# Splitting the store of a Gram tile: its high part moves one tile later in the queue

## The diff under test

Before, each own tile's low and high part are stored one behind the other when its last chunk has been transformed. After the change only the low part is stored there; the high part is stored 12 loads later, behind the load that goes into the place of the next (odd) tile's last chunk. For the last own tile (6) both stores stay together at the end. Sizes, buffers and the waits of the other engines stay as they are.

```diff
-                def keep(n):
+                def keep_low(n):
 
                     sp.wait_ge(dc_low, n + 1)
-                    to = kept.ap()[TILE_ORDER[n]]
-                    sp.dma_start(to[:, :, 1, :], low).then_inc(low_stored, 16)
-                    sp.dma_start(to[:, :, 0, :], high_of(n)).then_inc(high_stored, 16)
+                    sp.dma_start(kept.ap()[TILE_ORDER[n]][:, :, 1, :], low).then_inc(low_stored, 16)
+
+                def keep_high(n):
+
+                    sp.wait_ge(dc_high, n + 1)
+                    sp.dma_start(kept.ap()[TILE_ORDER[n]][:, :, 0, :], high_of(n)).then_inc(high_stored, 16)
 ...
                     sp.dma_start(xring[:, i % XRING],
                                  x_gram[TILE_ORDER[i // CHUNKS], CHUNK_ORDER[i % CHUNKS]]).then_inc(x_in[i % XRING], 16)
-                    if i >= XRING and (i - XRING) % (2 * CHUNKS) == CHUNKS - 1:
-                        keep((i - XRING) // CHUNKS)
+                    done, last = divmod(i - XRING, CHUNKS)
+                    if i >= XRING and last == CHUNKS - 1:
+                        if done % 2:
+                            keep_high(done - 1)
+                        else:
+                            keep_low(done)
 ...
-                keep(TILES - 2)
+                keep_low(TILES - 2)
+                keep_high(TILES - 2)
```

## The computation

```python
def layer(x, w_proj, fft_filter):                  # P = 8
    g = x.reshape(B, 32, C // 32, H, W)            # group norm, eps 1e-5
    n = ((g - mean(g)) / sqrt(var(g) + eps)).reshape(x.shape)
    y = einsum('oc,bchw->bohw', w_proj, n)
    yp = y.reshape(b, c, H // P, P, W // P, P).transpose(0, 1, 2, 4, 3, 5)
    yp = irfft2(rfft2(yp) * fft_filter, s=(P, P))  # each 8x8 patch by itself
    return x + yp.transpose(0, 1, 2, 4, 3, 5).reshape(b, c, H, W)
x = layer(x, L0_w_proj, L0_filter)
x = layer(x, L1_w_proj, L1_filter)
```

## The kernel as it stood

| what | value |
|---|---|
| median of 3 runs (lowest) | 672.2 us (669.64) |
| profiled execution: time, span | 667.42 us, 665.5 us |
| TensorE, VectorE, ScalarE busy over the span | 87%, 67%, 57% |
| bytes moved, mean rate | 151.17 MB, 227 GB/s |
| low-part stores issued (core 0) | at 60.8, 144.2, 226.8 and 310.3 us |
| low-part stores: issue to landing | median 14.7 us, at most 14.8 |
| ScalarE writes the last high values (its DC slot) of tile 1 and of tile 2 | at 104.62 and 143.25 us |
| DMA rate, 72 to 84 us, both parts of tile 0 in flight | 271 GB/s |
| all eight stores of both parts: issue to landing | median 20.1 us |

### One profiled run, no edit

The page is one execution under the profiler, slowest core; times in us unless marked ns, Lnnn a source line. Parts: engine busy times, 40 slices in busy tenths (PEclk is TensorE's granted clock), DMA queues, the critical chain, the costliest instruction groups (busy, mean ns, idle before and its releaser), DMA issues. The chain is left out here.

```text
span 665.5 us, 15486 instructions; the slowest of 8 cores (656.6 to 665.5 us)
## 1 busy us (share of the span) xinstructions
PE 581.7 (87%) x6385; PEld 522.5 (79%) x6385; DVE 443.8 (67%) x980; ACT 376.4 (57%) x685; POOL 114.0 (17%) x100
## 2 busy tenths in 40 slices
PE   3197969999799997999999799799899998499983
PEld 3197969999799997999998588577799496188551
DVE  0275847988578884788889698698349737308551
ACT  5685455683656845668350390057655855355854
POOL 0240510604206042060437200000000000000000
PEclk9599979999899997999999799799899999699997
DMA  8779995499954999447966599999856899999928
GB/s 266 242 211 280 271 261 185 145 277 276 260 185 154 280 264 279 167 136 233 278 175 153 106 226 232 246 268 190 176 203 227 270 241 191 290 264 198 349 106 325
DMA packets 192877, 151.17 MB, mean 227 GB/s; under 512 B 167572, under 2 KB 172456, under 8 KB 191528
## 3 DMA queue, kind: packets, MB, share of 16 engines
q1 hardware_dynamic: 191672, 148.50, 84.9%
q10 hardware_dynamic: 1136, 1.68, 0.8%
HBM read 68.33 MB, written 56.68 MB: 188 GB/s over the span
## 5 line engine op out<-in xcount | busy, mean ns | idle before, releaser
L462 PE MATMUL ps<-region,big 128*128 128x128 f32 x1392 | 167.6, 285 | 17.1 <-DVE high_low L605 13.4
L462 PEld LDWEIGHTS ps<-region,big 128*128 128x128 f32 x1392 | 165.5, 200 | 18.1 <-issue 17.8
L1183 DVE STREAM_TRANSPOSE big<-big 128x1024 f32<-128x1024 f32 x48 | 94.9, 2091 | 82.3 <-ACT big L848 82.3
L364 ACT ACTIVATE region<-big 128x1024 f16<-128x1024 f32 x96 | 100.5, 1047 | 24.7 <-DMA big<-x_gram 24.6
L975 PEld LDWEIGHTS ps<-region,high_low 128*128 128x128 f16 x1280 | 107.4, 99 | 6.7 <-issue 4.6
L975 PE MATMUL ps<-region,high_low 128*128 128x192 f16 x1280 | 109.4, 249 | 2.0 <-DMA high_low<-kept 1.7
L515 PE MATMUL ps<-region,high_low 128*128 128x64 f16 x512 | 98.6, 193 | 0.1
L651 DVE SCALAR_TENSOR_TENSOR region<-ps,tscale,region 128x512 f32<-128x512 f32 x119 | 86.9, 747 | 16.9 <-PE ps L522 16.0
L848 ACT COPY big<-ps 128x384 f32<-128x384 f32 x128 | 60.8, 479 | 48.0 <-PE ps L975 47.9
L992 PE MATMUL ps<-big,inv_sb 32*64 32x512 f32 x768 | 53.5, 618 | 12.6 <-ACT big L860 10.0
L387 ACT ACTIVATE big<-ps 128x504 f16<-128x504 f32 x88 | 50.0, 588 | 25.3 <-PE ps L462 24.3
(11 more groups left out here) (204 smaller groups left out, 874.8 us busy)
## 6 DMA issues: line engine op xcount, KB each, us to landing
big<-x_gram SPq DMA_DIRECT2D x96, 512.0 KB, 6.4
kept<-high_low SPq DMA_DIRECT2D x8, 3072.0 KB, 20.1
out<-big SPq DMA_DIRECT2D x32, 512.0 KB, 6.8
out<-wts SPq DMA_DIRECT2D x16, 512.0 KB, 6.7
pre_turned<-high_low SPq DMA_DIRECT2D x4, 1536.0 KB, 20.1
high_low<-pre_turned SPq DMA_DIRECT2D x4, 1536.0 KB, 7.5
big<-by_frequency SPq DMA_DIRECT2D x1, 3264.0 KB, 16.5
big<-by_frequency SPq DMA_DIRECT2D x3, 768.0 KB, 19.0
```

What stands on the lines that cost most here:

```text
L364: act.activation(junk[:, i % 2, :], xring[:, i % XRING].rearrange("p q n -> p (q n)"), ACT.Square, accum_out=ssq[:, t % 2, c:c + 1]).then_ ...
L462: mm = pe.matmul(psD[b % 4][:, P * q:P * (q + 1)], xring[:, i % XRING, 4 * (b % 2) + q, :], fwd_sb[:] if b < unscaled(t) else fwd_scale[:, ...
L1183: dve.transpose(v, v).then_inc(turned, 1)
```

## On the chip

Faster: a run takes 2.7% less time than it did.

| | before | after |
|---|---|---|
| median of four runs (lowest) | 670.92 us (666.98) | 659.96 us (650.2) |
| profiled execution: time, span | 667.42, 665.5 us | 650.2, 648.4 us |
| low store of tile 0 to low store of tile 6, core 0 | 60.80 to 310.33: 249.5 us | 58.94 to 289.57: 230.6 us |
| granted clock, 60 to 290 us, core 0 | 0.96 | 1.00 |

The ratio is 0.973, with a 95% interval of 0.9678 to 0.9782: faster by 2.7%, about 18 us.

The account below looks back on a forecast made before the run. TensorE was taken to bound the Gram stage except for ScalarE's waits for late chunks in odd tiles. Of at most 17.9 us, 16.5 would go with nothing added: 672.2 - 16.5 = 655.7 us, range 651 to 662.

Parts of the forecast that it names:

- the stall that was to go: Gram stage, odd tiles 1, 3 and 5: ScalarE waits for an input chunk, 14.5 of 17.9 us, 5.90 in tile 1.
- The store holds SyncE, so the load is issued late: SyncE's queue: the high store holds it 10.52 us, so the load behind is issued at 72.13, landing about 18 us later.
- 16.5 us of at most 17.9: Gram stage: all ScalarE waits for input chunks total 17.9 us, the most that can go; 16.5 us was expected.
- The bound: Gram stage: three tile pairs take 249.5 us; six tiles at undisturbed tile 2's 38.6 us take 231.6 us.
- about 2 us for tile 1: TensorE after tile 1's stall: a granted clock of 0.57 for some 6 us costs about 2 us more.
- the high store lands near 118 us: Odd tile's moments: store moved to about 103 us, 3.1 MB taking 11.6 us at 271 GB/s, behind two loads.
- slack until 121.76: Even tile's evictions: ScalarE asks for the high buffer at 118.30 us but needs it only by its third eviction.
- The rival: Moved high store takes 25 us, holding the even tile some 7 us, three times: about 677 us; slower by over 2%, 0.02.
- Nothing added elsewhere: Rest of the kernel: no time added, since TensorE's work and the later stages are untouched.

## Review

### Why the prediction was right, and where its steps were off

The prediction was 655.7 us with a range of 651 to 662 us, and faster by over 2% at 0.80; measured were a median of 659.96 us and a ratio of 0.973, where 655.7 of 672.2 us would be 0.975. The direction, the stall that was to go and nearly the size of the gain were right; the reason given for the stall was right in its cause, the high part's store ahead of the loads, and wrong in how the store delays them. That the median lies within the range is luck: the four executions took 650.20, 650.31, 669.61 and 672.67 us, so it stands between two pairs, and the two fastest lie just below the range.

**The main cause.** Before the change, load 26 (the third chunk of tile 2, the first load behind the stores of tile 0) stood in the queue behind 3.1 MB of the high part's store and landed at 90.4 us, 5.9 us after ScalarE asked for it in tile 1. The same happened in tiles 3 and 5, with waits of 4.2 and 4.5 us. With the store moved behind the next tile's last load, it landed at 76.3 us on the same core, and ScalarE's three waits of 14.6 us in all vanished. From the low store of tile 0 to that of tile 6 this core took 230.6 us instead of 249.5 us, 18.9 us less; over the eight cores it is 13.5 to 18.9 us.

**"The store holds SyncE, so the load is issued late": this reason was wrong.** With the changed order, but the load held back to 70.1 us, it landed after 5.1 us, at 75.2 us, and no stall came back; SyncE was held 12.46 us after the change too, and no wait for a chunk followed. What counts is the bytes ahead. With the high store one load behind the low store, load 26 was on time and load 27, right behind the store, came late: 9.1 us of stalls stayed on core 0, and the kernel took 669.12 us where that chip's kernel before took 673.88 and the one with the late load 661.85. With half the store left in its old place the load landed at 81.9 us, before the 84.5 us at which it is wanted, and the kernel was as fast as the changed one (666.85 against 667.09 us on one chip). The Trainium skill, page "DMA: Bandwidth & Descriptors", section "Queues, rings and completion order", states that on each DMA engine descriptors are consumed in ring order; the landings at 75, 82 and 90 us with none, half and all of the store ahead agree. No run put the store in another engine's queue, so how much of the delay is the order in the queue, and how much the store's use of the same DMA engines, is open.

**The size of the gain, 16.5 us of at most 17.9.** The bound came from six tiles at the 38.6 us of tile 2. It was slightly low for core 0, on which it was read: odd tiles, once undisturbed, take 38.2 to 38.5 us. The kernel's time goes by its slowest core, and that one went from 665.5 to 648.4 us, 17.1 us less. On core 0 ScalarE's waits are 14.6 of the 18.9 us. Most of the rest is the clock after a stall: TensorE idles, then works at 0.57 for 6 us, with 5.04 us of work in it, so an estimate is 5.04 x 0.43 = 2.2 us in tile 1; on another chip a stretch of 4 us right after the stall stood at 0.50, which is the lower of TensorE's two levels, 1.2 GHz of 2.4. The prediction had about 2 us for tile 1.

**The forecast that the high store lands near 118 us, with slack until 121.76.** The prediction set the store at 103 us, its time before the change, though the tile before it was to end earlier; it was issued at 94.8 us, and ScalarE asked earlier as well. The step that missed is the duration: 18.1 to 18.3 us to landing on the slowest core (16.5 to 16.8 on core 0) rather than the 15 foreseen, so ScalarE waited up to 7.2 us for it. But about 4.3 us of that it had waited for the scale before the change, and 0.7 us of tile 2 is what remained. The rival, a store of 25 us that holds the even tile by 7 us, did not come about: the moved store is behind two loads, not behind another 3.1 MB; tile 6's, which still stands behind its low store, took 26.4 us. The place is nearly free: without the three stores a kernel took 661.39 us, where one with them in the new place took 661.85 us on the same chip.

**"Nothing added elsewhere".** That holds on the first chip and on a fourth (672.14 to 656.85 us, ratio 0.9787), but not on all. On a third chip the change brought only a ratio of 0.9881 (674.83 to 667.09 us), with no stall left in its trace. There the granted clock fell to 0.81 in the midst of unbroken TensorE work, on all four cores of a die in the same stretch, and the span between the low stores of tiles 0 and 6 was 242.4 us on a core of that die, against 230.6 us on core 0 of the first chip; the kernel with half the store moved took 241.7 us on that same core. These 11.8 us, taken from the 18.9 us, leave 7.1 us, near the 7.7 us measured; this is an estimate, as it takes the kernel before to need the first chip's 249.5 us there. That is not shown, for the mean granted clock of the kernel before was lower on that chip too, 0.921 against 0.944. What a second chip showed is mixed. On one of its dies a kernel that kept part of the stalls had no window at 0.81 from 60 to 290 us, and two kernels without stalls had 13 to 25 of 115; on the other die all three had them, 8 to 15. So the lower clock went with the filled stalls on one die and was there without that on the other, in single executions of each kernel. How much of the lost gain is due to which stays open, as no trace of the kernel before comes from such a chip.

### What to carry to other kernels

Here a load's landing followed the bytes ahead of it in its queue and not its time of issue: 76.3 us when issued at 59.7, 75.2 when issued at 70.1. Find each load's deadline, and put a store whose buffer is needed late behind every load with an earlier deadline, also those that feed a side chain such as a scale. It need not be all of the store, as half of it moved was enough here, nor is any later place good: with the store six loads behind instead of twelve, the stall came back at the squares for the scale (21.3 us of waits on core 0). Where a change removes TensorE's last idle time, look at the granted clock on more than one chip before the gain is taken for granted.

### What the runs showed of the hardware that was not expected

SyncE was held for about 10 to 13 us by the DMA it issued right after a 3.1 MB store, whichever that was: the next store (10.52 us in tile 0) or a load of 512 KB (12.46 us after the change, 12.83 before it, there right after the second store). Issued 11.5 us after the store, the same load held it for 0.34 us. Behind half a store it held SyncE for 5.91 us.

The granted clock has a level between the two of TensorE: 0.81, seen on the third chip in stretches of about 15 us while TensorE was never idle, and over a whole die at once. On the first chip and the fourth the same program ran the stage at 1.00. The Trainium skill, page "TensorE: Matmul & The Clock Gate", section "Part 1: The HAM clock gate", states that a peak-current limit can take a whole die to 13/16 (81.2%) of the clock and hold it while the load lasts; the 0.81 on all cores of a die agrees. Two things in the traces differ, and the measurement decides: on two of the chips all eight cores had TensorE busy for 99% of the stage and none fell to 0.81, and where it did fall, it was back at 1.00 at 116 to 120 us with TensorE as busy as before (4.00 of 4 us), the moments having given way to the next transform.
